# A token tower's tail: 64-row products placed in both halves of the array, and expert biases added on VectorE

### What does this kernel compute?

```
h   = tok(x)                                   # running counts, projection to 64 features
xx, z = split(layernorm(h) @ W_in.T)           # 128 channels each
y   = selective scan of silu(conv(xx)), forwards and backwards, 16 states per channel
h1  = h + (layernorm(y) * ln_w + ln_b) * silu(z) @ W_out.T          # back to 64 features
f   = relu(layernorm(h1) @ Wi.T + bi)          # 128
for l in 0, 1:                                 # a group of 64 tokens has one expert, route[g]
    f = relu(f @ Ws[l].T + bs[l] + f @ Wr[l, route].T + br[l, route] + f)
out = h1 + f @ Wo.T + bo                       # 64 features
```

### What does the change do?

The matrices of the attention output and of the output product are stored as three pieces of 64 columns, so that the raw and the centred half of a block's result come out on one half of the partitions for p = 0 and on the other for p = 1. The variance products and the input products of the two blocks then take different halves of the array's rows, and stand next to each other in the order. The second reciprocal deviation of both blocks is one Ln and one Exp over 128 partitions, where it was two of each over 64.

The bias products over 512 columns are gone. In the last segment but one of the main loop two products compute the bias of every group (128 x 64 per layer), and ScalarE copies them to SBUF. After a layer, VectorE adds the bias from PSUM to SBUF, then takes the maximum with zero in place; ScalarE's ReLUs of the layers are gone.

```diff
@@ scalar, main loop
+                    if s == NSEG - 2 and n == 8:
+                        act.wait_ge(bg_ready, 1)
+                        act.activation(bg[:].rearrange("p l g -> p (l g)"), ps[:, SB_, 0:NL * NR], ACT.Copy
+                                       ).then_inc(bg_copied, 1)
@@ scalar, tail
             def rstd2(qq):
-                for p in range(2):
-                    act.wait_ge(q_var2, 2 * qq + p + 1)
-                    act.activation(rs[E:128, p, :], ps[E:128, bank_var[p], :], ACT.Ln, bias=eps[E:128, 0:1]
-                                   ).then_inc(q_ln2, 1)
-                for p in range(2):
-                    act.wait_ge(q_ln2, 2 * qq + p + 1)
-                    act.activation(rs[E:128, p, :], rs[E:128, p, :], ACT.Exp, scale=-0.5).then_inc(q_rs2, 1)
+                act.wait_ge(q_var2, 2 * qq + 2)
+                act.activation(rs[:, 0, :], ps[:, bank_var[0], :], ACT.Ln, bias=eps[:, 0:1]).then_inc(q_ln2, 2)
+                act.wait_ge(q_ln2, 2 * qq + 2)
+                act.activation(rs[:, 0, :], rs[:, 0, :], ACT.Exp, scale=-0.5).then_inc(q_rs2, 2)
...
                 rstd(qq + 1)
-                relu0(2 * qq, 0)
-                relu0(2 * qq + 1, 1)
-                relu1(2 * qq, 0)
                 save_h1(qq + 1)
-                relu1(2 * qq + 1, 1)
                 rstd2(qq + 1)
@@ vector, tail
+            def biased(l, qq, p):
+                q = 2 * qq + p
+                src, to, done = ((q_l0, fb, q_f1), (q_l1, fc, q_f2))[l]
+                dve.wait_ge(src, q + 1)
+                dve.tensor_tensor(to[:, p, :].rearrange("p (g t) -> p g t", t=TG),
+                                  ps[:, bank_ffn[p], :].rearrange("p (g t) -> p g t", t=TG),
+                                  bg[:, l, ds(q * GQ, GQ)].unsqueeze(2).to_broadcast([HID, GQ, TG]), ALU.add
+                                  ).then_inc(f_sum[l], 1)
+                dve.wait_ge(f_sum[l], q + 1)
+                dve.tensor_scalar(to[:, p, :], to[:, p, :], 0.0, None, ALU.max).then_inc(done, 1)
...
             with dve.Fori(0, Q // 2 - 1) as qq:
+                biased(0, qq, 0)
                 gated(qq + 1)
+                biased(0, qq, 1)
+                biased(1, qq, 0)
+                biased(1, qq, 1)
                 normed(qq + 1)
                 result(qq)
+            for l in range(NL):
+                for p in range(2):
+                    biased(l, Q // 2 - 1, p)
             result(Q // 2 - 1)
@@ tensor
             def attention_out(qq):
...
-                    pe.matmul(ps[:, bank_h1[p], :], wou[:], tt[:, p, :], start=True, stop=False)
-                    pe.matmul(ps[:, bank_h1[p], :], g36[:, 0:128], f36[:, ds(q * HC, HC)], start=False, stop=True
+                    pe.matmul(ps[:, bank_h1[p], :], wou[:, side(p)], tt[:, p, :], start=True, stop=False)
+                    pe.matmul(ps[:, bank_h1[p], :], g36[:, side(p)], f36[:, ds(q * HC, HC)], start=False, stop=True
...
             def var2(qq):
-                for p in range(2):
-                    pe.wait_ge(q_sq2, 2 * qq + p + 1)
-                    pe.matmul(ps[:, bank_var[p], :], con("one64")[E:128, :], sq[E:128, p, :], start=True, stop=True
-                              ).then_inc(q_var2, 1)
+                pe.wait_ge(q_sq2, 2 * qq + 2)
+                for p in range(2):
+                    pe.matmul(ps[cen(p), bank_var[0], :], con("one64")[cen(p), cen(p)], sq[cen(p), p, :],
+                              start=True, stop=True).then_inc(q_var2, 1)

             def ffn_in(qq):
-                for p in range(2):
-                    pe.wait_ge(q_hn, 2 * qq + p + 1)
-                    pe.matmul(ps[:, bank_in[p], :], wi_[E:128, :], hn[E:128, p, :], start=True, stop=True
+                pe.wait_ge(q_hn, 2 * qq + 2)
+                for p in range(2):
+                    pe.matmul(ps[:, bank_in[p], :], wi_[cen(p), :], hn[cen(p), p, :], start=True, stop=True
                               ).then_inc(q_w, 1)
...
+            def group_biases():
+                pe.wait_ge(bias_step, 5)
+                pe.wait_ge(d_built, TB * NSEG)
+                for l in range(NL):
+                    m = pe.matmul(ps[:, SB_, l * NR:(l + 1) * NR], brp[:, l * HID:(l + 1) * HID], ohr[:],
+                                  start=True, stop=True)
+                m.then_inc(bg_ready, 1)

             def layer(l, qq, p):
...
-                pe.matmul(ps[:, bank, :].rearrange("p (g t) -> p g t", t=TG), brp[:, l * HID:(l + 1) * HID],
-                          ohr[:, ds(q * GQ, GQ)].unsqueeze(2).to_broadcast([BR, GQ, TG]), start=True, stop=False)
                 for g in range(GQ):
                     m = pe.matmul(ps[:, bank, g * TG:(g + 1) * TG], we[:, p * GQ + g, l, :],
-                                  src[:, p, g * TG:(g + 1) * TG], start=False, stop=(g == GQ - 1))
+                                  src[:, p, g * TG:(g + 1) * TG], start=True, stop=True)
                 m.then_inc(done, 1)
```

More of the change, by code:

```diff
@@ L122, in bass_lm_tower @@
         tm = sb("tm", [E + 1, FR])
-        pt = sb("pt", [E + 1, 128])
+        pt = sb("pt", [E + 1, 3 * E])
         pmean = sb("pmean", [DI, 4])
@@ L131, in bass_lm_tower @@
         na = sb("na", [DI, K * N])
-        wou = sb("wou", [DI, 128])
+        wou = sb("wou", [DI, 3 * E])
         wi_ = sb("wi_", [128, HID])
         si = sb("si", [HID, NL, HID])
-        wo_ = sb("wo_", [HID, 128])
+        wo_ = sb("wo_", [HID, 3 * E])
         brh = sb("brh", [BR, NL * HID], BF16)
         brp = sb("brp", [BR, NL * HID], BF16)
+        bg = sb("bg", [HID, NL, NR])
         rtb = sb("rtb", [BR, NR], I32)
@@ L158, in bass_lm_tower @@
         gx = sb("gx", [DI, FR])
-        GC = 3 * 128
+        GC = 3 * E + 2 * DI
         g36 = sb("g36", [FR, GC], BF16)
@@ L197, in bass_lm_tower, with raw, cen, side @@
         gwh = big[0:FR, 15696 + GC:15696 + 2 * GC].bitcast(BF16).rearrange("p (r c) -> p r c", r=2)
[L198 to L202, removed]
+        xd = big[0:R, 16608:16864].rearrange("p (k d) -> p k d", k=K)
+        dw = big[0:R, 16864:17120].rearrange("p (k d) -> p k d", k=K)
+        br = big[0:BR, 17120:17376]
+        brr = big[0:BR, 17376:17632]
+        rest = big[:, 17632:17888].rearrange("p (v f) -> p v f", v=2)
+        def raw(p):
+            return slice(p * E, (p + 1) * E)
+        def cen(p):
+            return raw(1 - p)
+        def side(p):
+            return slice(p * E, (p + 2) * E)
         sq, rs, tt, hn, fa, fb = (hb[:, 0, 3 + 2 * w:5 + 2 * w, :] for w in range(6))
@@ L251, in bass_lm_tower @@
                              "l0_ready", "f1_ready", "l1_ready", "f2_ready", "wo_ready", "out_ready"))
+        bg_ready, bg_copied = sem("group_biases"), sem("group_biases_copied")
+        f_sum = [sem(f"f{l + 1}_summed") for l in range(NL)]
         we_loaded = [[sem(f"experts_loaded{p}{half}") for half in range(2)] for p in range(2)]
@@ L388, in _ @@
                     sp.wait_ge(q_out, 2 * qq + p + 1)
-                    sp.dma_start(out[:, ds((2 * qq + p) * HC, HC)], z[0:E, ds((2 * qq + p) * HC, HC)]
+                    sp.dma_start(out[:, ds((2 * qq + p) * HC, HC)], z[raw(p), ds((2 * qq + p) * HC, HC)]
                                  ).then_inc(out_stored, 16)
@@ L392, in _ @@
                 sp.wait_ge(q_out, q + 1)
-                sp.dma_start(out[:, q * HC:(q + 1) * HC], z[0:E, q * HC:(q + 1) * HC]).then_inc(out_stored, 16)
+                sp.dma_start(out[:, q * HC:(q + 1) * HC], z[raw(q % 2), q * HC:(q + 1) * HC]).then_inc(out_stored, 16)
             sp.wait_ge(out_stored, 16 * Q)
@@ L556, in early @@
                         act.wait_ge(q_o, q + 1)
-                        act.activation(sq[E:128, q, :], ps[E:128, early_h1[q], :], ACT.Square).then_inc(q_sq2, 1)
-                        act.activation(z[0:E, q * HC:(q + 1) * HC], ps[0:E, early_h1[q], :], ACT.Copy)
+                        act.activation(sq[cen(q), q, :], ps[cen(q), early_h1[q], :], ACT.Square).then_inc(q_sq2, 1)
+                        act.activation(z[raw(q), q * HC:(q + 1) * HC], ps[raw(q), early_h1[q], :], ACT.Copy)
                     elif step == 9:
                         act.wait_ge(q_var2, q + 1)
-                        act.activation(rs[E:128, q, :], ps[E:128, early_var[q], :], ACT.Ln, bias=eps[E:128, 0:1]
+                        act.activation(rs[cen(q), 0, :], ps[cen(q), early_var[q], :], ACT.Ln, bias=eps[cen(q), 0:1]
                                        ).then_inc(q_ln2, 1)
@@ L564, in early @@
                         act.wait_ge(q_ln2, q + 1)
-                        act.activation(rs[E:128, q, :], rs[E:128, q, :], ACT.Exp, scale=-0.5).then_inc(q_rs2, 1)
+                        act.activation(rs[cen(q), 0, :], rs[cen(q), 0, :], ACT.Exp, scale=-0.5).then_inc(q_rs2, 1)
                     elif step == 13:
@@ L623, in save_h1 @@
                     act.wait_ge(q_o, 2 * qq + p + 1)
-                    act.activation(sq[E:128, p, :], ps[E:128, bank_h1[p], :], ACT.Square).then_inc(q_sq2, 1)
```

(69 more changed lines are left out.)

### Where does the old version spend its time?

One profiled execution on the slowest core, in us unless ns is written; L12 is line 12 of the kernel. 1 busy time (PEld: TensorE's weight loads), 2 busy tenths in 40 slices (PEclk: granted clock), 3 DMA queues, 4 the chain that ended last, 5 costly groups with the idle time before them and its releaser, 6 DMA issues.

```text
span 526.7 us, 7159 instructions
## 1 busy us (share of the span) xinstructions
PE 469.7 (89%) x2354; PEld 237.0 (45%) x2354; DVE 432.3 (82%) x493; ACT 390.1 (74%) x711; POOL 353.2 (67%) x180
## 2 busy tenths in 40 slices
PE   3558879999989899999999998999999889999996
PEld 2334344444445445444444354444445333456555
DVE  6897668989999999989999999999999999422321
ACT  2036578888897989889897879898897987555651
POOL 4433057787878888887888878888878987331230
PEclk9999959999999999999999999999999999999999
DMA  8404603354544464454555465745544542043451
GB/s 273 134 0 169 240 21 151 159 174 174 210 174 161 161 239 159 171 179 189 201 192 180 186 206 178 250 170 189 199 172 168 217 176 80 0 123 94 146 151 49
DMA packets 24146, 85.08 MB, mean 162 GB/s; under 512 B 3630, under 2 KB 13999, under 8 KB 15663
## 3 DMA queue, kind: packets, MB, share of 16 engines
q1 hardware_dynamic: 22082, 81.24, 43.1%
q0 software_dynamic: 1152, 3.15, 2.3%
q10 hardware_dynamic: 876, 0.24, 0.2%
HBM read 80.82 MB, written 3.80 MB: 161 GB/s over the span
## 4 chain that ended last, share of the span: by engine, by line
PE 35%; ACT 28%; DVE 23%; issue 8%; DMA 2%; POOL 2%; ACTq 1%; POOLq 1%; DVEq 0%
DVE big L904 13%; PE ps L1158 12%; ACT big L508 11%; ACT ps L525 10%; PE ps L1137 5%; PE ps L1230 5%; DVE bd L880 4%; PE ps L1118 3%; ACT dut L498 2%; PE ps L1090 2%; PE ps L1104 2%; ACT xe L485 2%; DMA ch<-chan 1%; ACT xe L483 1%; POOL big L428 1%
## 5 line engine op out<-in xcount | busy, mean ns | idle before, releaser
L428 POOL TENSOR_TENSOR big<-big 128x1024 f32<-128x1024 f32 x128 | 300.8, 2363 | 57.4 <-DVE big L904 55.1
L904 DVE TENSOR_TENSOR_SCAN big<-ps,carry,big 128x512 f32<-128x512 f32 x192 | 236.9, 1269 | 10.3 <-ACT ps L525 9.3
L1158 PE MATMUL ps<-big,cf 128*128 128x512 f32 x512 | 240.7, 603 | 1.2 <-POOL big L428 1.2
L525 ACT ACTIVATE ps<-dl,na 128x512 f32<-128x512 f32 x256 | 176.7, 697 | 24.4 <-DVE big L904 23.4
L508 ACT ACTIVATE big<-ps 128x512 f32<-128x512 f32 x252 | 135.3, 592 | 21.5 <-PE ps L1137 21.5
L1158 PEld LDWEIGHTS ps<-big,cf 128*128 128x128 f32 x512 | 91.7, 190 | 109.9 <-issue 100.2
L1137 PE MATMUL ps<-bd,dut 32*128 32x256 f32 x1024 | 77.1, 417 | 23.7 <-ACT big L508 21.9
L1137 PEld LDWEIGHTS ps<-bd,dut 32*128 32x128 f32 x1024 | 48.3, 192 | 75.4 <-ACT big L508 45.7
L904 DVE TENSOR_TENSOR_SCAN big<-ps,big 128x512 f32<-128x512 f32 x64 | 75.9, 1213 | 7.1 <-ACT ps L525 6.8
L880 DVE TENSOR_TENSOR bd<-ps,cf 128x512 f32<-128x512 f32 x64 | 42.7, 669 | 4.6 <-PE ps L1137 2.6
L316 POOL DMA_DIRECT2D wes<-wsum x24 | 13.1, 546 | 45.1 <-issue 43.7
(11 more groups left out here) (172 smaller groups left out, 360.5 us busy)
## 6 DMA issues: line engine op xcount, KB each, us to landing
big<-crow SPq DMA_DIRECT2D x64, 1024.0 KB, 4.7
wes<-wsum SPq DMA_DIRECT2D x40, 128.0 KB, 3.0
wes<-wsum POOLq DMA_DIRECT2D x24, 128.0 KB, 2.8
big<-tokrow SPq DMA_DIRECT2D x2, 1024.0 KB, 6.3
big<-wr SPq DMA_DIRECT2D x1, 2048.0 KB, 11.4
wsum<-big SPq DMA_DIRECT2D x1, 2048.0 KB, 7.6
h_t<-z SPq DMA_DIRECT2D x8, 128.0 KB, 2.8
crow<-cst SPq DMA_DIRECT2D x8, 64.0 KB, 4.6
```

What stands on the lines that cost most here:

```text
L428: pool.tensor_tensor(pv[:, at % NPV], hb[:, s % 2, 2 * j:2 * j + 2, :], cr[:, blk % NCR, n:n + 2, :], ALU.mult).then_inc(p_done, 1)
L525: act.activation(ps[:, AB + st % NA, :], dl[:, s % 3, :], ACT.Exp, scale=na[:, k * N + n:k * N + n + 1]).then_inc(a_ready, 1)
L904: dve.tensor_tensor_scan(h, way(ps[:, AB + st % NA, :]), h, initial, ALU.mult, ALU.add).then_inc(scan_done, 1)
L1158: pe.matmul(ps[:, YB, :], con("cen128"), pv[:, at % NPV, w, :], start=False, stop=stop).then_inc(sum_done, 1)
```

### How fast was the old version?

| | |
|---|---|
| time, median of 3 | 527.92 us |
| profiled execution, its own time | 528.33 us |
| its span | 526.7 us |
| granted TensorE clock, mean | 0.987 |

### What happened to the run time?

The edit cost 1.6% of the run time.

The changed kernel takes 535.2 us, the median of 4 runs (530.57 to 538.05), against 527.32 us before: 1.0157 times the time before, with a 95% interval of 1.0116 to 1.0198. It became slower by 7.9 us, where 523.3 us, 4.6 less than the 527.92 known then, were forecast; a fourth run of the kernel before has since moved its median to 527.32. Ratios here leave out runs more than 1.5% above a kernel's fastest, and such runs are partly those in which TensorE's clock fell, so medians of all runs stand beside them.

What follows compares the result with a forecast made beforehand. The prediction took PE to bound the tail's rounds, with GpSimd's expert loads close by. Gains of about 2, 2 and 0.5 us plus some 0.3 made 4.8 us, less a few tenths: 523.3 us, range 520.3 to 526.8.

Steps and rivals of the forecast that it cites:

- A full clock: In the tail's rounds: TensorE's clock is full, with PE busy 18.34 of 19.00 us and so the bound.
- A second bound, GpSimd's loads: In the tail: expert loads issued after block 0's layer 1 limit a round to 17.4 us, 16.9 after the change.
- The 0.5 us that the last of the three rounds was to gain: Last tail round, already at the bound of expert loads: gains about 0.5 us, the other two about 2 us each.
- Three quarters of a pair's time left: Tail's pairs of 64-row products, 1.98 us each: partly side by side, saving about 0.5 us per pair.
- a forecast of about 17.0: PE's tail round falls from 19.0 to about 17.0 us through fewer bias products and overlapping pairs.
- the forecast's sum of 4.8 us: Whole tail: savings of its three rounds plus some 0.3 us at start and end, less a few tenths.
- Four bias products off PE, eight passes onto VectorE: Per tail round: PE loses about 0.9 us; VectorE's four additions and four maxima, some 6 us on 5.44, fit.
- The way to the other side: Tail: VectorE's order delays biases, PE waits 1.5 us or more per round, pairs do not overlap; about 530 us.

### Why was the prediction wrong?

**The main cause.** TensorE's granted clock fell from 1.00 to 0.50 in the tail. The shorter rounds made PE wait 0.82 us for the loads of the experts' matrices, shortly behind waits of 0.29 and 0.86 us; in the 6 us up to there it was busy for 4.32 us, and the next 17 us ran at half the clock. Rounds that take 17.17 and 16.12 us when the loads and their waits are left out took 25.68 and 20.96 us, and the tail (from the start of the last scan products to the end) 81.05 instead of 67.43 us. That is 13.6 us for waits and clock together, and it outweighs the 4.8 us (72.26 to 67.43) which the change saves without them. What shows the cause: an idle product of 0.92 us (a matmul whose result nobody reads), put on PE once a round in front of the products that wait for experts, kept the clock at 1.00 in the profiled execution and brought the kernel from 535.2 to 525.48 us, with all loads in place. The same idle product at the 0.86 us wait instead left the fall there, and the kernel took 531.72 us.

**A full clock.** The prediction took the clock as full in the tail. This step failed: I carried the clock of the kernel before into the changed one without asking what the new waits do to it. Before, PE paused 0.64 us in a round of 19.00 us, and the clock stayed. The Trainium skill, "TensorE: Matmul & The Clock Gate", section "HAM oscillation — how this bites in real kernels", describes a kernel whose products are shorter than the wait for the next slice, and which begins every slice at the lower clock. The trace has the lower clock behind a wait for loads too, but here the wait of 0.82 us is shorter than the 1.97 us of products ahead of it.

**A second bound, GpSimd's loads.** The prediction saw that expert loads issued after layer 1 of the first block would come too late for rounds under about 16.9 us, and that such a bound stands close by is right: the round of 17.10 us was followed by the wait of 0.82 us. Two sizes were wrong. The loads landed 14.2 us after that layer's end, where 13.05 us were read from the trace before; with 0.25 us to PE's start and two layers of 1.77 us I now estimate the bound at 18.0 us, so that rounds of about 17.0 us had to wait. And I let such a wait cost only itself; with the clock behind it the round took 8.5 us more than without loads (25.68 against 17.17). The 0.5 us that the last of the three rounds was to gain because of this bound came out for another reason: from first layer product to first layer product it went from 16.60 to 16.12 us with the loads left out, where PE waits 1.13 us for VectorE's normalisation and 0.86 us for ScalarE's ReLU.

**Three quarters of a pair's time left.** The prediction let two 64-row products, placed in different halves of the array, keep three quarters of their time. The pairs take 1.08 and 1.13 us where they took 1.98, a little over half. The Trainium skill, "TensorEngine Tiling (Array Packing)", section "Theoretical Speedup", gives up to 2 times for a dimension of 64 or less, and the trace agrees: 1.98 to 1.08. But the two input products that now end together leave PE nothing to do during ScalarE's ReLU of the first block: PE waits 0.86 us there and 0.29 us ahead of the variance products, where it had waited 0.64 us in all. The first round came out right (17.10 us for a forecast of about 17.0) by luck, because these misses and the smaller gain from the biases cancel; so did the forecast's sum of 4.8 us, which the tail reaches when the loads are left out. The added waits made PE emptier, and the clock was lost behind them.

**Four bias products off PE, eight passes onto VectorE.** The prediction took 0.9 us off PE per round and let VectorE's additions and maxima hide. They hid: VectorE is busy for 9.7 us of a round of 17.1. The gain was smaller than forecast: with the biases moved alone the rounds went from 19.00 to 18.42 and from 16.60 to 16.00 us, 0.6 us each. Yet that kernel took 528.52 us against 526.47 before: in the profiled execution its last stretch waited 0.78 us for experts, then ran at half the clock, and took 17.86 us where it had taken 14.10.

**The way to the other side.** It was named as VectorE's fixed order holding up the ReLUs, with pairs that do not overlap and about 530 us. The time did end there and beyond, but not by that way: the pairs overlap, and with the pairs alone, and no work of the layers on VectorE, the kernel took 532.36 us; its profiled execution, a long one of 536.39 us, has two falls of the clock.

**What stays open.** Filling the wait for experts is what kept the clock, but such a wait isn't needed for every fall: the second one, soon after 500 us, had only the 0.86 us wait ahead of it, and with the pairs alone one came behind waits of 1.12 and 0.86 us. Nor is it enough each time: the kernel before waited 0.62 us for experts at 514.7 us and stayed at 1.00, and with the idle product at the 0.86 us wait a later wait of 0.81 us for experts passed too. How empty PE is does not settle it either. With the idle product in the wait for experts, PE was busy for only 2.01 of the 4 us from 504 to 508 us, and the clock stayed at 1.00. So which pauses tip it isn't settled, and each kernel has one trace; the mean clocks of the other runs (0.946 to 0.955 in the four of the changed kernel, 0.964 to 0.986 in the ten with that idle product, 0.961 to 0.990 in those of the kernel before) say that the difference is not that of one execution. Nor did I look for the reason why the part ahead of the tail was 2.8 us shorter; the runs of the kernel before alone spread over more than that.

### What carries over to other kernels?

When PE is the bound and its work gets shorter, ask what it waits for next, and add the clock to the price of that wait: here a round with 0.8 us of waiting for loads took 8.5 us longer than one without. Before taking products off PE, it may pay to move the loads or the activation that will end last earlier, which no run here tried; as a test, an idle product in the wait showed here that the time lay in the clock. Read the granted clock by stretch of the stage that changed, since the mean over the span (0.947 against 0.987) hides a stage at half speed and mixes it with others: here the clock also differed from 40 to 62 us (0.69 against 1.00), far ahead of the tail.

### What did the runs show of the hardware that was not expected?

- Idle work made the kernel faster: with three products of 0.92 us that nobody reads the median is 9.7 us lower (535.2 to 525.48).
- A fall came behind pauses of under 0.9 us each: after PE was busy 1.42, 1.72 and 1.18 us of three stretches of 2 us, the clock went to 0.50, although PE was busy without a pause when it fell and for the 17 us in which it stayed down.
- Two float32 products over 64 rows, two instructions each, that follow each other in the order took 1.08 us together where they had taken 1.98. Two of the four instructions start at 465.12 us, where before they started one by one, so the second product does not seem to wait for the first one's second instruction.
